# Paired small products, later expert weights and unread products in the drain of a fused conv, attention and expert kernel

## The diff under test

The plan no longer puts two steps in places 6, 8 and 9 of turn 16; the larger ring of expert weights starts with the first slot worked on in turn 17, not with a segment, and these weights are loaded up to six places ahead of their step. VectorE makes two masks earlier, and in the drain the residual before the closing of a chunk. The small products of tokens, scores and sums alternate between the two halves of the array. A new function `keep_busy` issues products that nobody reads: 3 behind each step from turn 17 on, and 64 ahead of the last segment's first step.

```diff
-                for _ in range(2 if NG <= t < NG + 3 and here % PLACES in (6, 8, 9) else 1):
+                for _ in range(2 if NG < t < NG + 3 and here % PLACES in (6, 8, 9) else 1):
...
-    late_slot = next((s.slot0 for s in segs if s.routed >= LATE), NQ)
+    late_slot = next((q for q in range(NQ) if step_place[step_of[q]] >= LATE * PLACES + 2), NQ)
...
-            weight = after(None, routed * PLACES + (0 if routed > NG else 6) + q - seg_of_slot[q].slot0)
+            weight = after(None, max(LATE * PLACES, routed * PLACES, step_place[step_of[q]] - 6))
...
-                if (t, 0) in FINISH:
+                if (t, 0) in FINISH and on(t):
                     close_last(FINISH[t, 0])
                 if on(t - 3):
                     residual(t - 3)
+                if (t, 0) in FINISH and not on(t):
+                    close_last(FINISH[t, 0])
...
+                if on(t - 2):
+                    for n in range(2):
+                        mask(t - 2, n)
                 if on(t - 1):
                     norm_stats(3, t - 1, relu_done[3], 2 * t)
                 bias_results(t, 9)
                 if on(t - 2):
-                    for n in range(2):
-                        mask(t - 2, n)
-                if on(t - 1):
-                    norm_shift(3, t - 1)
-                if on(t - 2):
                     normalizer(t - 2)
                 bias_results(t, 10)
+                for s in routed_at(t, True):
+                    take_offsets(s)
                 if on(t - 2):
                     mask(t - 2, 2)
                     mask(t - 2, 3)
+                if on(t - 1):
+                    norm_shift(3, t - 1)
+                if on(t - 2):
                     weigh(t - 2)
-                for s in routed_at(t, True):
-                    take_offsets(s)
...
-                if on(t - 1):
-                    root(3, t - 1)
                 if on(t + 1):
                     high(0, t + 1, conv_done[1], t * 3 + 3)
                 evict(t, 10)
+                if on(t - 1):
+                    root(3, t - 1)
...
-                for q in range(2):
-                    for n, (wt, half) in enumerate(((w_hi, 0), (w_hi, 1), (w_lo, 0))):
+                for n, (wt, half) in enumerate(((w_hi, 0), (w_hi, 1), (w_lo, 0))):
+                    for q in range(2):
...
-                for h in range(2):
-                    q = slice(64 * h, 64 * h + 64)
-                    k_, q_ = A["kT"][q, n, :], A["qT"][q, n, :]
-                    pe.matmul(tile[:, h, 0:S], k_[:, 0:128], q_, start=True, stop=True)
-                    mm = pe.matmul(tile[0:T2, h, S:S + T2], k_[:, 128:S], q_[:, 128:S], start=True, stop=True)
+                rows_ = [slice(64 * h, 64 * h + 64) for h in range(2)]
+                for h, q in enumerate(rows_):
+                    pe.matmul(tile[:, h, 0:S], A["kT"][q, n, 0:128], A["qT"][q, n, :], start=True, stop=True)
+                for h, q in enumerate(rows_):
+                    mm = pe.matmul(tile[0:T2, h, S:S + T2], A["kT"][q, n, 128:S], A["qT"][q, n, 128:S], start=True, stop=True)
...
-                    p = 2 * n + c_
-                    for h in range(2):
-                        o = slice(64 * h, 64 * h + 64)
-                        b = 2 * p + h
-                        v0, v1, v2 = (vt[r, p, 128 * s_ + 64 * h:128 * s_ + 64 * h + 64]
-                                      for r, s_ in ((slice(0, 64), 0), (slice(64, 128), 0), (slice(0, T2), 1)))
-                        at_ = 218 * c_
-                        pe.matmul(tile[o, 1, at_ + 141:at_ + 218], v2, st[0:T2, b, S:S + T2], start=True, stop=True)
-                        pe.matmul(tile[o, 0, S * c_:S * c_ + S], v0, st[0:64, b, 0:S], start=True, stop=True)
-                        mm = pe.matmul(tile[o, 1, at_:at_ + 141], v1, st[64:128, b, 64:S], start=True, stop=True)
+                    p, at_ = 2 * n + c_, 218 * c_
+                    for r, s_, dst, from_ in ((slice(0, T2), 1, tile[:, 1, at_ + 141:at_ + 218], S),
+                                              (slice(0, 64), 0, tile[:, 0, S * c_:S * c_ + S], 0),
+                                              (slice(64, 128), 0, tile[:, 1, at_:at_ + 141], 64)):
+                        for h in range(2):
+                            o = slice(64 * h, 64 * h + 64)
+                            mm = pe.matmul(dst[o], vt[r, p, 128 * s_ + 64 * h:128 * s_ + 64 * h + 64],
+                                           st[r, 2 * p + h, from_:S + T2 if s_ else S], start=True, stop=True)
...
+            def keep_busy(count):
+
+                for _ in range(count):
+                    pe.matmul(conv_bank[0][:, :], w_hi[1][:, 0:128], w_hi[1][:, 0:512], start=True, stop=True)
+
             def expert_steps(t, k):
 
                 for step in STEPS_AT.get(places(t, k), ()):
                     hidden, turned_, result = STEPS[step]
+                    if turned_ == SEGS[-1].slot0:
+                        keep_busy(64)
                     tile = take(pe, "step", step)
...
                         mm.then_inc(expert_product_done, 1)
+                    if t > NG:
+                        keep_busy(3)
 
             for t in range(TURNS):
+                if t == NG + 1:
+                    pe.wait_ge(relu_done[3], 2 * NG)
```

More of the change, by code:

```diff
@@ L1054, in _ @@
                 if on(t - 2):
-                    for n in range(2):
-                        mask(t - 2, n)
+                    normalizer(t - 2)
+                bias_results(t, 10)
+                for s in routed_at(t, True):
+                    take_offsets(s)
+                if on(t - 2):
+                    mask(t - 2, 2)
+                    mask(t - 2, 3)
                 if on(t - 1):
@@ L1059, in _ @@
                 if on(t - 2):
-                    normalizer(t - 2)
-                bias_results(t, 10)
-                if on(t - 2):
-                    mask(t - 2, 2)
-                    mask(t - 2, 3)
                     weigh(t - 2)
-                for s in routed_at(t, True):
-                    take_offsets(s)
                 if on(t - 1):
```

## The program it belongs to

```python
h = relu(conv2d(layernorm(x), conv1))          # [128, 128, 64, 3]
h = relu(conv2d(layernorm(h), conv2))
h = relu(conv2d(layernorm(h), conv3))          # 256 channels
tok = layernorm(concat(h[:, :128], h[:, 128:])) @ out_w + out_b
h = concat([tok, txt], axis=1)                 # [128, 205, 64]
h = h + gated_linear_attention(layernorm(h))   # scan over 205 tokens
x = layernorm(h)
w, e = top2_softmax(x @ gate_w + gate_b)       # of 16 experts
moe = sum(w * (relu(x @ w1[e] + b1[e]) @ w2[e] + b2[e]))
out = h + layernorm(x + moe)
```

## The kernel as it stood

| | |
|---|---|
| time, median of 3 | 2129.35 us (2127.34 to 2129.88) |
| the profiled execution | 2122.89 us, span 2121.1 us, mean granted clock 0.882 |
| busy, share of the span | TensorE 83%, VectorE 65%, ScalarE 58%, GpSimd 53% |
| 1440 to 1560 us (steady) | TensorE busy 115.79 us of 120, VectorE 96.58, ScalarE 79.11, GpSimd 78.59; clock 0.97 |
| 1800 to 1860 us (drain) | TensorE busy 42.45 us of 60, clock 0.69 |
| 1920 to 1980 us | TensorE busy 29.48 us of 60, clock 0.50 |
| 1980 to 2040 us | TensorE busy 35.14 us of 60, clock 0.50 |
| 2040 us to the end | TensorE busy 6.80 us of 81, clock 0.50 |

### Profiler output for the unedited kernel

One profiled execution on the slowest core, in us unless ns is written; L12 is line 12 of the kernel. 1 busy time (PEld: TensorE's weight loads), 2 busy tenths in 40 slices (PEclk: granted clock), 3 DMA queues, 4 the chain that ended last, 5 costly groups with the idle time before them and its releaser, 6 DMA issues.

```text
span 2121.1 us, 33160 instructions
## 1 busy us (share of the span) xinstructions
PE 1767.6 (83%) x9872; PEld 1037.5 (49%) x9872; DVE 1388.5 (65%) x3080; ACT 1223.4 (58%) x2741; POOL 1121.9 (53%) x1036
## 2 busy tenths in 40 slices
PE   4689889799999999999999999999998867675440
PEld 1234444355555555555555555555555544555430
DVE  3344676757687878787878787878776583554124
ACT  2346575658485958586767675767665635443220
POOL 3111210706475757575757575757574757174755
PEclk9899899899999999999999999999997866675555
DMA  4000010224454545353545444545444537555532
GB/s 165 16 18 19 1 46 1 82 77 133 114 142 111 147 107 153 102 158 101 157 106 155 110 136 124 139 118 140 118 133 118 145 98 197 145 156 138 151 100 48
DMA packets 308435, 234.59 MB, mean 111 GB/s; under 512 B 98272, under 2 KB 290656, under 8 KB 308128
## 3 DMA queue, kind: packets, MB, share of 16 engines
q1 hardware_dynamic: 262120, 193.70, 32.5%
q0 software_dynamic: 26624, 26.93, 5.4%
q10 hardware_dynamic: 19512, 11.84, 2.1%
HBM read 169.67 MB, written 62.66 MB: 110 GB/s over the span
## 4 chain that ended last, share of the span: by engine, by line
POOL 43%; issue 36%; PE 9%; DVE 6%; ACT 2%; DMA 2%; SPq 1%; ACTq 0%; POOLq 0%; DVEq 0%
POOL xs_dram L1446 20%; POOL got L1463 13%; POOL act L1393 6%; PE conv_bank L1507 3%; PE double L1618 2%; POOL res L1393 2%; PE double L1607 1%; PE double L1531 1%; POOL st L1463 1%; ACT x_room L1103 1%; PE double L1612 1%; DVE stats L748 1%; DMA x_tile<-xs_dram 1%; DVE full L765 1%; DMA xs_dram<-rows,slot 0%
## 5 line engine op out<-in xcount | busy, mean ns | idle before, releaser
L1507 PE MATMUL conv_bank<-act,w_hi 128*128 128x512 f16 x2400 | 744.0, 392 | 80.4 <-POOL act L1393 63.7
L1446 POOL DMA_INDIRECT xs_dram<-rows,slot x416 | 483.4, 1162 | 192.8 <-issue 125.1
L1463 POOL DMA_INDIRECT got<-es_dram,slot x390 | 403.8, 1035 | 133.7 <-issue 116.3
L1393 POOL TENSOR_TENSOR act<-full,act 128x512 f16<-128x512 f32 x128 | 156.9, 1252 | 591.7 <-ACT act L1110 591.4
L1507 PE MATMUL conv_bank<-act,w_lo 128*128 128x512 f16 x1200 | 469.0, 391 | 0.0
L1507 PEld LDWEIGHTS conv_bank<-act,w_hi 128*128 128x128 f16 x2400 | 235.5, 100 | 382.6 <-issue 95.9
L1507 PEld LDWEIGHTS conv_bank<-act,w_lo 128*128 128x128 f16 x1200 | 119.4, 100 | 154.3 <-issue 15.8
L953 DVE TENSOR_TENSOR o_tile<-o_tile,expert 128x256 f32<-128x256 f32 x152 | 71.3, 469 | 184.5 <-ACT o_tile L1257 184.5
L1248 ACT ACTIVATE xT<-double 128x256 f32<-128x256 f32 x176 | 66.1, 375 | 207.5 <-PE double L1618 181.2
L1252 ACT ACTIVATE hid<-double,expert 128x128 f32<-128x128 f32 x608 | 172.5, 372 | 2.0 <-issue 2.0
L1618 PE MATMUL double<-expert,hid 128*128 128x64 f32 x1216 | 167.0, 284 | 2.9 <-ACT hid L1252 2.9
(11 more groups left out here) (264 smaller groups left out, 3385.5 us busy)
## 6 DMA issues: line engine op xcount, KB each, us to landing
expert<-in_experts SPq DMA_DIRECT2D x590, 128.5 KB
x_tile<-xs_dram SPq DMA_DIRECT2D x176, 128.0 KB
es_dram<-o_tile SPq DMA_DIRECT2D x176, 128.0 KB
x_room<-in_x SPq DMA_DIRECT2D x16, 768.0 KB, 4.6
stream<-tok_dram SPq DMA_DIRECT2D x16, 768.0 KB
tok_dram<-tm SPq DMA_DIRECT2D x13, 576.0 KB
xs_dram<-rows,slot POOLq DMA_INDIRECT x416
got<-es_dram,slot POOLq DMA_INDIRECT x390
```

The costliest lines, as they stand in the source:

```text
L1393: last = pool.tensor_tensor(halves(k, 1)[:, w], full_of(k)[:, w], halves(k, 0)[:, w], ALU.subtract)
L1446: pool.indirect_dma_start(xs_dram[s.no % XR], bass.IndirectOffsetOnAxis(ap=slot[0:p, s.no % GR, m, col:col + 1], axis=0), rows[0:p, rows_a ...
L1463: pool.indirect_dma_start(got[BUFFER[c]][0:p, col - first, m, :], None, es_dram[s.no % ER][0:s.slots * QR], bass.IndirectOffsetOnAxis(ap=s ...
L1507: mm = pe.matmul(dst, wt[k][:, o:o + T], src[:, half, w_in, :, kh:kh + J], start=(n == 0), stop=(n == last_n))
```

## A guess before measuring

The prediction took TensorE to bound the steady part: about 3 us a turn over some 14 turns gives -42 us, the drain -25 us, so 2129 - 42 - 25 = 2062 us, range 2020 to 2110.

## Timing with the edit

Run time went up by 1.4%.

The changed kernel takes 2158.39 us (median of four runs, 2154.01 to 2159.9) where the kernel before took 2128.35 us: a ratio of 1.0141, with a 95% interval from 1.0119 to 1.0162. It is 30 us slower. The profiled execution has a span of 2158.2 us (2121.1 before), a mean granted clock of 0.890 (0.882 before), and TensorE busy 82% of it (83% before).

What follows compares the result with a forecast made beforehand.

Steps and rivals of the forecast that it cites:

- TensorE is what bounds the steady part, because it is busy 115.8 of 120 us.: Steady turns: TensorE bounds the kernel, one turn takes 109.1 us; what its queue gives up should shorten every turn.
- Pairing the sums is worth 1.5 us a turn.: Sums, 6.1 us of a turn: issuing products in pairs on different array columns could save 3.0 us; 1.5 counted.
- The paired scores are worth 1 us a turn.: Score products in steady turns, 15.1 us busy in three turns: the change may give 1 us a turn.
- The scores' wait for the masks, 2.5 us, is worth 0.5 to 1 us a turn.: Steady turns: masks come earlier on VectorE, so the scores' 2.5 us wait shrinks, counted as 0.5 to 1 us.
- At full clock a step of the drain takes 2.7 us for 4.05, 24 us in all.: Drain: three unread products lift the clock from 0.50; 1.35 us saved a step over some 18 steps, -24 us.
- Earlier weights take 5 us off the 7.55 us stall.: Drain: weights fetched up to six places ahead, during the last scatter, take about 5 us off a 7.55 us stall.
- The 64 products cost 4 us.: Between the last two segments: about 27 us of unread products at half clock, mostly in TensorE's idle time, +4 us.
- The way to the other side that was named: Drain clock not lifted: 1.3 us lost in some 26 steps, 64-product block overhangs 7 us, pairs bring nothing; about 2170 us.

## Afterwards

### Why the prediction was wrong

**What happened.** The kernel got 30 us slower because its steady turn, 113.2 us for 109.5, is not bound by TensorE but by a loop that runs through GpSimd: input of the first convolution (conv1), conv1 itself, its norm, input of conv2, 26 scatters one behind the other (38.4 us), input of the next conv1. The change made the stretch of TensorE ahead of conv1, which is outside that loop, 5.2 us shorter (15.6 us for 20.8; 2.5 of it had been a wait for masks, and most of the rest was work at half clock behind that wait). So TensorE came early to the next conv1 and stood idle there for 7.0 us a turn in place of about 1. In that idle time its granted clock fell from 1.00 to 0.50, which is 1.2 GHz for 2.4, and the first products of conv1, which are in the loop, ran at half speed: 2.0 to 2.8 us more a turn. The 26 scatters took 1.2 us more, 39.6 us. With the order of work on VectorE and ScalarE put back and the rest of the change kept, the kernel took 2122.8 us beside 2123.6 us for the kernel before: that order is the cause of the whole loss. Of its two parts, put alone into the kernel before, making the first two masks earlier on VectorE cost 15 us, and making the third norm's inverse deviation (ScalarE) and shift (VectorE) later cost 13.5 us.

**How far the mechanism is shown.** For the masks it is: when the idle time that they make was filled with 24 unread products a turn, the clock stayed at 1.00 and the turn fell from 111.5 to 109.4 us, though TensorE had 5.2 us more to do. For the later deviation and shift it is shown that the 26 scatters take 39.6 us for 38.4 and that TensorE's idle time at conv1 grows from 1.2 to 3.1 us; what makes the scatters longer was not isolated. With the order put back they took 38.4 us again, and with only the deviation (and the pairs) put back still 39.6, so VectorE's order is left as the likely place. In the changed kernel, filling the wait ahead of conv1 with 28 unread products brought the first part of conv1 back to 10.0 us but the turn down by 1.3 us only: the longer scatters stayed, and a second wait, 1.7 us behind the sums, let the clock fall again.

The Trainium skill, in the page TensorE: Matmul & The Clock Gate, section "HAM oscillation — how this bites in real kernels", describes a kernel whose engine waits between bursts of products and starts each burst at the lower clock. The trace agrees: 7.04 us idle, then 0.50.

**Step by step.**

- "TensorE is what bounds the steady part, because it is busy 115.8 of 120 us." This step failed, and the sum with it. A part of that busy time was itself work at half clock behind a wait, and nothing of it says what ends last at the start of a turn. The page of the kernel before had the answer: its chain that ended last was 43% GpSimd and 9% TensorE, and TensorE's wait for GpSimd at conv1 was there in every turn, 12.3 us in ten.
- "Pairing the sums is worth 1.5 us a turn." The two halves of the array do run together: half of the sums took 1.56 us for 3.06, so 3.0 us a turn. But the step behind them then waited 1.7 us for ScalarE's copy of its input, and the clock fell to half behind that wait. With the order of before on VectorE and ScalarE and the pairs kept, the turn was 109.9 us, for 109.5 without them.
- "The paired scores are worth 1 us a turn." They are worth next to nothing: at full clock the two groups of a turn took 1.28 and 1.47 us in pairs, and 1.33 and 1.47 us in the order of before.
- "The scores' wait for the masks, 2.5 us, is worth 0.5 to 1 us a turn." The wait went, and the turn got longer. It had delayed an engine that was ahead of the loop.
- "At full clock a step of the drain takes 2.7 us for 4.05, 24 us in all." The step did take 2.70 us where the clock was up, from 2059.3 to 2062.0 us. The count of such steps failed: of the eleven intervals between the last twelve steps only three took 2.7 to 3.1 us. Two took 4.66 us, with unread products at half clock, and one, with the stall of the next point in it, 10.98 us, for 10.99 before. The first ones, 3.5 to 4.7 us and one of 9.9, held waits for the input tiles. From the start of the last scatter to the end it took 171.0 us for 173.3, and 172.4 us with no unread product at all. The tile loads leave the DMA queue of SyncE 3.1 to 3.5 us apart, before as after (timeline of that queue, changed kernel):

```profile
2032.34 0.43 SPq L639 DMA_DIRECT2D x_tile<-xs_dram  x1
...
2035.58 0.43 SPq L639 DMA_DIRECT2D x_tile<-xs_dram  x1
2036.05 0.43 SPq L646 DMA_DIRECT2D es_dram<-o_tile  x1
2036.53 0.94 SPq L659 DMA_DIRECT2D o_d<-y_square  x2
2037.51 2.42 SPq L652 DMA_DIRECT2D stream<-tok_dram  x2
...
2042.48 0.43 SPq L639 DMA_DIRECT2D x_tile<-xs_dram  x1
```

  The next tile came 6.9 us later (8.1 before), behind output stores, a stream load and a load of weights in the same queue, and TensorE waited 5.70 us for it.
- "Earlier weights take 5 us off the 7.55 us stall." They did not: it is 8.25 us. The stall was not a wait for weights: in the kernel before, the last load of that step's weights was issued at 2020.7 us, 10 us before the stall began. The timelines of ScalarE, before and after, show what released the step. It reads `xT`, and ScalarE's copy of that tile stands behind the inverse deviation of an output chunk (`y_rstd`), which waits 8.86 us for VectorE's variance in both kernels. The copy starts at 2037.83 and 2075.16 us, the step at 2038.29 and 2075.62. No run moved that instruction.

```profile
2037.37 0.31 ACT L1096 ACTIVATE y_rstd<-y_var,eps 128x13 f32<-128x13 f32 x1 [8.86 <-DVE y_var L972]
...
2037.83 0.37 ACT L1248 ACTIVATE xT<-double 128x256 f32<-128x256 f32 x1
```

```profile
2074.70 0.31 ACT L1099 ACTIVATE y_rstd<-y_var,eps 128x13 f32<-128x13 f32 x1 [8.86 <-DVE y_var L972]
...
2075.16 0.37 ACT L1251 ACTIVATE xT<-double 128x256 f32<-128x256 f32 x1
```

- "The 64 products cost 4 us." They cost the last segment nothing: with three more they ran for 16.21 us in the wait for its first tile and ended 1.5 us before that tile's first product.
- The plan, which the prediction did not price apart, moved work: turn 16, with single steps in place of double ones, was 99.5 us for 116.8, and the way from there to the last scatter 226.8 us for 209.9. By these two rows it comes to nothing; the plan was not run alone.
- The way to the other side that was named, 2170 us because the unread products don't lift the clock, is near the measured time but was not what happened: the clock rose in the drain (0.82 from 2020 to 2086 us, 0.50 without these products), and the loss lies ahead of it. Its sum also counts 26 steps on the path where the forecast counts 18.

### What to carry to other kernels

An engine that is nearly always busy is not the bound if it waits at one place of every turn for another engine, however shortly: follow the loop from that place and price only what lies in it. Work or waiting taken from TensorE outside such a loop becomes idle time, and that idle time can make the kernel slower: here the next products in the loop started at half clock behind it. A cheap test is to fill the idle time with products that nobody reads: if the turn gets shorter with more work, the clock was the price. And where the profile calls a stall "issue", look at what stands ahead in the queue of the engine that makes the input.

### What the runs showed of the hardware

TensorE's clock fell to half at a wait of 1.66 us between small products: with the wait at conv1 filled by unread products, a step's result products behind the sums took 1.81 us for 1.00. Where the pairs were put back that wait is gone, and the clock in that place is 1.00 (1112 to 1125 us).

VectorE was held up beside GpSimd. In the changed kernel VectorE's small addition to an expert result, 0.42 us elsewhere, took 5.71 us once in each of nine turns, for just as long as GpSimd's five elementwise instructions beside it ran without a pause (timelines of VectorE and GpSimd). In the kernel before the same addition fell between two of them, at 1187.77 us, and took 0.42 us.

```profile
1096.16 5.71 DVE L953 TENSOR_TENSOR o_tile<-o_tile,expert 128x256 f32<-128x256 f32 x1 [1.02 <-ACT o_tile L1260]
...
1096.19 3.18 POOL L1396 TENSOR_TENSOR act<-full,act 128x512 f16<-128x512 f32 x3
1099.33 2.25 POOL L1396 TENSOR_TENSOR res<-full,res 128x512 f16<-128x512 f32 x2
```

The Trainium skill, in the page SBUF — State Buffer, section "Who interferes with whom", says that a VectorE instruction with two SBUF inputs contends with a GpSimd instruction that reads SBUF. The trace agrees: 5.71 us for 0.42.
